# Summing the scan's states with identity matmuls, the convolution folded into the projection, GpSimd out of the loop

## The edit

The sum over the states becomes 16 accumulating fp32 matmuls of 512 columns per batch with the identity as weights, into a new PSUM bank `ps_y` (two per group), and ScalarE copies the sum out. The convolution's taps are multiplied into four copies of the projection's weights once; per batch 8 matmuls of 256 columns on shifted views of `xT` take the place of 2 matmuls and the convolution on VectorE. `u` is made by VectorE, the first columns of `decay` are zeroed once, and GpSimd has nothing left in the loop. `ps_z` is gone; z shares `ps_v`. VectorE's order per group goes from drive, scan, weigh to scan, drive of the next group, weigh. The diff, cut to its core:

```diff
@@ gpsimd
-            nc.gpsimd.memset(xp[:, :, :], 0.0).then_inc(consts_ready, 1)
+            nc.gpsimd.memset(xT[:, 0:TAPS - 1], 0.0).then_inc(consts_ready, 1)
+            nc.gpsimd.memset(decay[:, :, :, :, 0:1], 0.0).then_inc(consts_ready, 1)
...
-            def drive_input(b, p):
-            def add_states(b, g):
-            def turn(b, p, first, more):
...
-            turns(pool, turn)
@@ scalar
+            def conv_sigmoid(b):
...
+                for m in range(HALF):
+                    own.count(nc.scalar.activation(sig[:, m, :], ps_x[:, m, :], ACT.Exp, scale=-1.0, bias=vec[:, 5, m:m + 1]))
+            def keep_y(b):
+                wait_past(act, out_ps, b)
+                act.wait_ge(summed, (b + 1) * GROUPS)
+                nc.scalar.activation(y[:, :, :], ps_y[:, :, :], ACT.Copy).then_inc(y_ready, 1)
...
                 for g in range(GROUPS):
+                    if not first and g == 1:
+                        keep_y(b - 1)
                     decays(b, p, g)
...
                         if g == 1:
-                            keep_xz(b + 1)
-                        if g == 3:
                             conv_sigmoid(b + 1)
+                        if g == 2:
+                            gate_sigmoid(b + 1)
@@ tensor
             def project(b):
                 for m in range(HALF):
-                    mm = nc.tensor.matmul(ps_x[:, m, :], w_in[:, m * P:(m + 1) * P], xT[:, :], start=True, stop=True)
+                    for k in range(TAPS):
+                        mm = nc.tensor.matmul(ps_x[:, m, :], w_tap[:, k, m * P:(m + 1) * P], xT[:, k:k + S],
+                                              start=(k == 0), stop=(k == TAPS - 1))
...
+            def add_states(b, g):
+                pe.wait_ge(hc_ready, b * GROUPS + (g + 1))
+                if g == 0:
+                    wait_past(pe, y_ready, b)
+                for i in range(SG):
+                    mm = nc.tensor.matmul(ps_y[:, :, :], ident[:, :], hc[:, g % 2, i, :, :],
+                                          start=(g == 0 and i == 0), stop=(g == GROUPS - 1 and i == SG - 1))
+                mm.then_inc(summed, 1)
...
                 for g in range(GROUPS):
                     spread(b, p, g)
+                    if g:
+                        add_states(b, g - 1)
+                    elif not first:
+                        add_states(b - 1, GROUPS - 1)
@@ vector
-            def convolve(b):
...
+            for k in range(TAPS):
+                nc.vector.tensor_tensor(w_tap[:, k, :], w_in[:, 0:DI], conv_w[:, k, :], ALU.mult).then_inc(tap_ready, 1)
...
             def make_xc(b, p):
                 dve.wait_ge(conv_exp, b + 1)
-                dve.wait_ge(conv_ready, b + 1)
-                nc.vector.tensor_tensor(xc[p][:, :, :], conv[:, :, :], sig[:, :, :], ALU.mult).then_inc(xc_ready, 1)
+                for m in range(HALF):
+                    ins = nc.vector.scalar_tensor_tensor(out=xc[p][:, m, :], in0=ps_x[:, m, :], scalar=vec[:, 0, m:m + 1],
+                                                         in1=sig[:, m, :], op0=ALU.add, op1=ALU.mult)
...
+                nc.vector.tensor_tensor(u[p][:, :, :], dt[p][:, :, :], xc[p][:, :, :], ALU.mult).then_inc(u_ready, 1)
...
                 for g in range(GROUPS):
-                    group(b, p, g)
+                    scan_group(b, g)
+                    if g < GROUPS - 1:
+                        drive_group(b, p, g + 1)
+                    elif more:
+                        drive_group(b + 1, 1 - p, 0)
+                    weigh_group(b, g)
```

More of the change, by code:

```diff
@@ L201, in scan_stage @@
         w_out = c.sb("w_out", [P, HALF, D])
-        conv_w = c.sb("conv_w", [P, HALF, TAPS])
-        vec = c.sb("vec", [P, 5, HALF])
+        conv_w = c.sb("conv_w", [P, TAPS, DI])
+        w_tap = c.sb("w_tap", [P, TAPS, DI])
+        vec = c.sb("vec", [P, 6, HALF])
         a_neg = c.sb("a_neg", [P, NS])
@@ L209, in scan_stage @@
         xr = c.sb("xr", [P, TT, D])
-        xT = c.sb("xT", [P, S])
-        xp = c.sb("xp", [P, HALF, TAPS - 1 + S])
-        conv = c.sb("conv", [P, HALF, S])
+        xT = c.sb("xT", [P, TAPS - 1 + S])
         sig = c.sb("sig", [P, HALF, S])
@@ L226, in scan_stage @@
         hc = c.sb("hc", [P, 2, SG, HALF, S])
-        y2 = c.sb("y2", [P, SG, HALF, S])
         y = c.sb("y", [P, HALF, S])
@@ L237, in scan_stage @@
         ps_x = c.ps("ps_x", [P, HALF, S])
-        ps_z = c.ps("ps_z", [P, HALF, S])
         ps_v = c.ps("ps_v", [P, HALF, S])
+        ps_y = c.ps("ps_y", [P, HALF, S])
         ps_b = [c.ps(f"ps_b{i}", [P, SG, S]) for i in range(2)]
@@ L250, in scan_stage @@
         xz_ps = c.sem("xz_ps")
-        xp_sb = c.sem("xp_sb")
+        tap_ready = c.sem("tap_ready")
         z_exp = c.sem("z_exp")
-        conv_ready = c.sem("conv_ready")
         conv_exp = c.sem("conv_exp")
@@ L262, in scan_stage @@
         decay_exp = c.sem("decay_exp")
-        decay_cut = c.sem("decay_cut")
         b_ps = c.sem("b_ps")
@@ L290, in _ @@
             loads = [(w_in[:, :], T["w_in"]), (w_x[:, :, :], T["w_x"]), (w_dt[:, :, :], T["w_dt"]),
-                     (w_out[:, :, :], T["w_out"]), (conv_w[:, :, :], T["conv_w"]), (vec[:, :, :], T["scan_vec"]),
+                     (w_out[:, :, :], T["w_out"]), (conv_w[:, :, :], T["conv_w"]), (vec[:, 0:5, :], T["scan_vec"]),
                      (a_neg[:, :], T["a_log"])]
@@ L324, in _ @@
             nc.gpsimd.memset(pick32[:, :, :], 0.0).then_inc(consts_ready, 1)
-            nc.gpsimd.memset(xp[:, :, :], 0.0).then_inc(consts_ready, 1)
+            nc.gpsimd.memset(xT[:, 0:TAPS - 1], 0.0).then_inc(consts_ready, 1)
+            nc.gpsimd.memset(decay[:, :, :, :, 0:1], 0.0).then_inc(consts_ready, 1)
             nc.gpsimd.memset(mean_w[:, :], 1.0 / DI).then_inc(consts_ready, 1)
-            pool.wait_ge(consts_ready, 3)
+            pool.wait_ge(consts_ready, 4)
             nc.gpsimd.affine_select(out=pick32[:, :, :], in_=pick32[:, :, :], compare_op=ALU.not_equal, fill=1.0,
@@ L331, in _ @@
                 .then_inc(consts_ready, 1)
-            def drive_input(b, p):
-                hold(pool, dt_ready, b + 1)
-                nc.gpsimd.tensor_tensor(u[p][:, :, :], dt[p][:, :, :], xc[p][:, :, :], ALU.mult)\
-                    .then_inc(u_ready, 1)
-            def add_states(b, g):
[L341 to L350, removed]
-            def turn(b, p, first, more):
[L353 to L366, removed]
-            turns(pool, turn)
         @block.scalar
@@ L374, in _ @@
             nc.scalar.activation(a_neg[:, :], a_neg[:, :], ACT.Copy, scale=-1.0).then_inc(a_ready, 1)
-            act.wait_ge(a_ready, 1)
+            nc.scalar.activation(vec[:, 5, :], vec[:, 0, :], ACT.Copy, scale=-1.0).then_inc(a_ready, 1)
+            act.wait_ge(a_ready, 2)
+            act.wait_ge(consts_ready, 5)
             nc.scalar.preload_act_table_set("natural_log_exp_and_others")
@@ L380, in keep_x @@
                 act.wait_ge(xT_ps, b + 1)
-                nc.scalar.activation(xT[:, :], ps_v[:, 0, :], ACT.Copy).then_inc(xT_sb, 1)
+                nc.scalar.activation(xT[:, TAPS - 1:], ps_v[:, 0, :], ACT.Copy).then_inc(xT_sb, 1)
             def sigmoid(dst, ready):
@@ L386, in sigmoid, with gate_sigmoid @@
                 nc.scalar.activation(dst, dst, ACT.Exp, scale=-1.0).then_inc(ready, 1)
[L388 to L391, removed]
+            def gate_sigmoid(b):
                 wait_past(act, gate_ready, b)
                 act.wait_ge(xz_ps, 2 * b + 2)
-                own.link(nc.scalar.activation(gsig[:, :, :], ps_z[:, :, :], ACT.Exp, scale=-1.0))
+                own.link(nc.scalar.activation(gsig[:, :, :], ps_v[:, :, :], ACT.Exp, scale=-1.0))
                 sigmoid(gsig[:, :, :], z_exp)
@@ L398, in conv_sigmoid @@
                 wait_past(act, xc_ready, b)
-                act.wait_ge(conv_ready, b + 1)
-                own.link(nc.scalar.activation(sig[:, :, :], conv[:, :, :], ACT.Exp, scale=-1.0))
+                act.wait_ge(xz_ps, 2 * b + 1)
+                for m in range(HALF):
+                    own.count(nc.scalar.activation(sig[:, m, :], ps_x[:, m, :], ACT.Exp, scale=-1.0, bias=vec[:, 5, m:m + 1]))
+                own.settle()
                 sigmoid(sig[:, :, :], conv_exp)
+            def keep_y(b):
+                wait_past(act, out_ps, b)
+                act.wait_ge(summed, (b + 1) * GROUPS)
+                nc.scalar.activation(y[:, :, :], ps_y[:, :, :], ACT.Copy).then_inc(y_ready, 1)
             def softplus(b):
@@ L419, in decays @@
                     s = g * SG + i
-                    nc.scalar.activation(decay[:, g % 2, i, :, :], dt[p][:, :, :], ACT.Exp,
+                    nc.scalar.activation(decay[:, g % 2, i, :, 1:], dt[p][:, :, 1:], ACT.Exp,
                                          scale=a_neg[:, s:s + 1]).then_inc(decay_exp, 1)
@@ L461, in _ @@
             keep_x(0)
-            keep_xz(0)
             conv_sigmoid(0)
+            gate_sigmoid(0)
             softplus(0)
```

(67 more changed lines are left out.)

## The program it belongs to

```python
xz = jnp.einsum('btd,ed->bte', x, W_in)                  # 128 -> 2 * 256
xp, z = (xz[..., :D_INNER], xz[..., D_INNER:])
xc = lax.conv_general_dilated(jnp.transpose(xp, (0, 2, 1)), conv_w, window_strides=(1,),
        padding=[(D_CONV - 1, 0)], feature_group_count=D_INNER, ...) + conv_b[None, :, None]   # 4 taps, per channel
xc = _silu(jnp.transpose(xc, (0, 2, 1)))
ssm = jnp.einsum('bti,si->bts', xc, W_x)
Bp, Cp = (ssm[..., :D_STATE], ssm[..., D_STATE:])        # 16 states
dt = jax.nn.softplus(jnp.einsum('bti,oi->bto', xc, W_dt) + b_dt)
A = -jnp.exp(A_log)
def step(h, inp):
    x_t, b_t, c_t, dt_t = inp
    dA = jnp.exp(dt_t[..., None] * A)
    h = dA * h + dt_t[..., None] * b_t[:, None, :] * x_t[..., None]
    y_t = jnp.einsum('bds,bs->bd', h, c_t)
    return (h, y_t)
...
y = (y - mu) * lax.rsqrt(var + LN_EPS) * ln_g + ln_b
y = y + xc * D_param
y = y * _silu(z)
return jnp.einsum('bti,di->btd', y, W_out)
```

## Baseline

| what | value |
|---|---|
| time, median of 3 runs | 7811.01 us (7809.29 to 7812.06) |
| span of the profiled execution | 7804.0 us |
| first and last start of the scan (L630) | 36.1 and 1033.6 us |
| VectorE busy, 400 to 500 us | 90.83 us of 100 |
| TensorE busy, 400 to 500 us | 45.80 us of 100 |
| ScalarE, GpSimd busy, 400 to 500 us | 30.06, 34.46 us of 100 |
| granted TensorE clock, 400 to 500 us (1 is full speed) | 0.57 |
| TensorE busy and granted clock, slices 31 to 33 of 40 of the page | 90% or more, 0.9 or more |

### Profiler output for the unedited kernel

One profiled execution on the slowest core, in us unless ns is written; L12 is line 12 of the kernel. 1 busy time (PEld: TensorE's weight loads), 2 busy tenths in 40 slices (PEclk: granted clock), 3 DMA queues, 4 the chain that ended last, 5 costly groups with the idle time before them and its releaser, 6 DMA issues. The chain is left out here.

```text
span 7804.0 us, 104376 instructions
## 1 busy us (share of the span) xinstructions
PE 5942.7 (76%) x33834; PEld 4963.4 (64%) x33834; DVE 5059.6 (65%) x8716; ACT 2721.1 (35%) x7154; POOL 906.1 (12%) x500
## 2 busy tenths in 40 slices
PE   4444469986800016999999999999999999998698
PEld 3333358874700015887788778877887788787476
DVE  8999954443598974676667666766676667665312
ACT  3323234441100002444444444444444444443234
POOL 3333310000000750000000000000000000001000
PEclk6555579997955558999999999999999999998799
DMA  0000000003000001000000000000000000000000
GB/s 9 7 6 7 6 15 9 10 13 92 0 0 0 2 13 64 14 18 19 23 12 18 19 23 12 18 19 23 12 18 19 23 12 18 21 16 17 8 11 14
DMA packets 255483, 127.51 MB, mean 16 GB/s; under 512 B 143657, under 2 KB 248001, under 8 KB 252737
## 3 DMA queue, kind: packets, MB, share of 16 engines
q1 hardware_dynamic: 255041, 121.95, 5.7%
HBM read 71.19 MB, written 50.72 MB: 16 GB/s over the span
## 5 line engine op out<-in xcount | busy, mean ns | idle before, releaser
L2094 PE MATMUL cross_ps_u<-cross_pT,cross_cx 128*128 128x256 f32 (+1 forms) x6144 | 1416.3, 380 | 0.5 <-ACT cross_uT L2215 0.5
L2314 DVE COPY cross_pT<-cross_fill 128x512 f32<-128x512 f32 x1024 | 703.8, 687 | 847.4 <-PE cross_fill L2023 801.7
L2094 PEld LDWEIGHTS cross_ps_u<-cross_pT,cross_cx 128*128 128x128 f32 (+1 forms) x6144 | 1139.4, 190 | 146.9 <-ACT cross_uT L2215 0.9
L2337 DVE TENSOR_REDUCE cross_max<-cross_ring 128x1 f32<-128x512 f32 (+1 forms) x1536 | 1035.2, 678 | 257.1 <-PE cross_ring L2009 248.9
L2244 ACT ACTIVATE cross_prob<-cross_ring,cross_negmax 128x512 f32<-128x512 f32 (+1 forms) x1536 | 1024.5, 676 | 468.9 <-DVE cross_negmax L2340 465.7
L2023 PE MATMUL cross_fill<-const_ident,cross_prob 128*128 128x128 f32 (+1 forms) x6144 | 944.9, 276 | 133.7 <-ACT cross_prob L2244 83.2
L2023 PEld LDWEIGHTS cross_fill<-const_ident,cross_prob 128*128 128x128 f32 (+1 forms) x6144 | 734.7, 141 | 369.6 <-issue 122.7
L2009 PE MATMUL cross_ring<-cross_cTh,cross_qh 128*128 128x512 f32 (+1 forms) x1536 | 735.4, 479 | 36.1 <-DVEq L2159 19.6
L1630 PE MATMUL dout_ps<-dout_w,delta_o 128*128 x512 | 61.3, 282 | 791.9 <-DMA dout_w<-in_delta_out_dram 782.2
L2215 ACT ACTIVATE cross_pT<-cross_fill 128x384 f32<-128x384 f32 (+1 forms) x1024 | 336.0, 381 | 905.4 <-PE cross_fill L2023 904.1
L2009 PE MATMUL cross_ring<-cross_cTh,cross_ql 128*128 128x512 f32 (+1 forms) x1536 | 605.3, 394 | 0.0
(11 more groups left out here) (399 smaller groups left out, 10768.6 us busy)
## 6 DMA issues: line engine op xcount, KB each, us to landing
skew_rel_dram<-cross_ext SPq DMA_DIRECT2D x16, 1632.0 KB, 5.3
cross_cs<-in_ctx_dram SPq DMA_DIRECT2D x16, 704.0 KB
cross_rel<-skew_rel_dram SPq DMA_DIRECT2D x16, 616.0 KB, 4.7
skew_prob_dram<-cross_pcat SPq DMA_DIRECT2D x16, 616.0 KB, 5.5
ffn_w<-in_ffn_w_dram SPq DMA_DIRECT2D x32, 256.0 KB, 2.7
experts_w<-in_moe_w_dram SPq DMA_DIRECT2D x16, 256.0 KB, 2.9
dproj_wpad<-in_delta_w_dram SPq DMA_DIRECT2D x1, 3000.0 KB, 10.6
cross_pcat<-skew_prob_dram SPq DMA_DIRECT2D x16, 152.0 KB, 3.5
```

The source lines that it names most:

```text
L2094: mm = nc.tensor.matmul(ps_u[:, 0:S], cx[0:m, kt, :], pT[0:m, h % 2, kt, :], start=(kt == 0), stop=(kt == AT - 1), skip_group_check=True)
L2314: return nc.vector.tensor_copy(dst, src)
L2337: own.count(nc.vector.tensor_reduce(max3[:, n % 2, i:i + 1], ring[k % RING][:, 0:CHUNK[i]], AX, ALU.max))
```

## Measured

New time over old: 1.0079, so slower.

| kernel | time, median | against before |
|---|---|---|
| before | 7810.15 us (7807.32 to 7812.06, 4 runs) | |
| after | 7867.41 us (7864.21 to 7877.37, 4 runs) | 1.0079, 95% interval 1.0064 to 1.0093 |

The change makes the kernel 57 us slower. The forecast was 7765 us, and faster.

The account below looks back on a forecast made before the run. VectorE, busy for about 91 of 100 us, was taken to bound the stage; a batch falls from 62.8 to about 60 us (55 at the fast clock, 78 at the slow), 16 x 2.8 = 45 us less: 7765 us, range 7660 to 7890.

Parts of the forecast that it names:

- VectorE's own work: VectorE's instructions in the stage: alone it would need some 49 us a batch, where a batch took about 62.8.
- the wait for the zeroed column of the decays: VectorE's wait for the column of decay zeroed in each batch: its end gives 2 to 3 us a batch.
- the contention with GpSimd: VectorE's tensor_scalars and casts of B and C, slowed while GpSimd works: its end saves about 5 us beyond the convolution's 5.5.
- TensorE in the loop: Add and odd work queue ahead of the next spread; VectorE has one 2.29 us scan to cover; identity matmuls 2.0 or 3.8.
- The estimate at the fast clock: Longer of TensorE's and VectorE's work per group, plus 2.3 us for drive and weighing: 55 us a batch at fast clock.
- I expect about 0.8 ... That gives about 60 us.: TensorE, busy for 60 to 75%, is granted a clock of about 0.8, so a batch takes about 60 us.
- its own sum: The batch time from TensorE's and VectorE's work group by group: 55 us at the fast clock, 78 at the slow one.
- The way to slower that the prediction named: Gaps of some 2 us in every group keep the clock near 0.6: about 70 us a batch, 7925 us; slower 0.3.

## Looking back

### Why the prediction was wrong

**The main cause.** The change put TensorE between two steps of VectorE. In the new order VectorE wants the spread of B for the next group one scan, 2.28 us, after the weighing; but TensorE does its queue in order, and there the add of the states just weighed (3.46 us on average) and the odd jobs (projections and means of the batches before and after) come first. The drive waited 20.7 us a batch for that spread, and VectorE's relief was only 16.7. So a batch took 66.8 us where it took 62.8. With TensorE's queue reordered alone, the spread of B ahead of the add, the kernel took 7609.95 us where the change took 7867.41 and the wait was gone; with VectorE's order put back alone it took 7658.22 us, and the wait fell from 330.4 to 55.3 us in all. The clock rose in both, and the add fell to 2.70 us; but with the order of the change and an add of 2.15 us, 179.1 us of waiting stayed, so it isn't the clock alone.

**VectorE's own work: right, and some 3 us too cautious.** The forecast was 49 us a batch with the convolution, the wait for the zeroed column of the decays and the contention with GpSimd gone. The trace after has 46.1 us outside the wait, and the kernel with TensorE's queue reordered takes 50.5 us, with 5.2 us of waiting for ScalarE in it. The contention shows in instructions that the change leaves as they were: the tensor_scalar of the layernorm took 1389 ns on average with GpSimd in the loop and 342 without, the casts of B and C 2022 and 2274 ns and 281. The 1389 is a mean of two kinds: the shortest before took 340 ns, the longest 2452, and a GpSimd add takes about 2.36 us. No run put GpSimd back alone, but the trace before shows the wait itself, in a scan:

```profile
359.94 2.36 POOL L349 TENSOR_TENSOR scan_y<-scan_y,scan_hc 128x1024 f32<-128x1024 f32 x1
...
361.11 3.34 DVE L630 TENSOR_TENSOR_SCAN scan_h<-scan_decay,scan_drive 128x1024 f32<-128x1024 f32 x1
```

The scan starts while GpSimd's add runs and ends 2.15 us after the add's end at 362.30 us; alone it takes 2.29. The Trainium skill's page SBUF — State Buffer, section "SBUF: two separate sides", says that some of VectorE's instructions share a pair of ports with GpSimd under an exclusive lock and that the loser waits for the whole instruction; the numbers here agree with it.

**TensorE in the loop: the right mechanism.** The prediction said that the add and the odd work stand ahead of the spread, and put the two identity matmuls at 2.0 us at the fast clock and 3.8 at the slow one. The traces have 1.98 (in the kernel with the gap filled) and 3.78 (in the change).

**The estimate at the fast clock: some 2 us low.** The forecast was 55 us a batch. With the gap in which TensorE waits for the weighing filled by useless matmuls, at a granted clock of 0.97 and in the order of the change, a batch takes 57.2 us.

**The step that failed: "I expect about 0.8 ... That gives about 60 us."** The prediction read the granted clock off TensorE's busy share, and a batch off the clock. TensorE was busy for 74 to 76 of 100 us, at the top of the 60 to 75% that it assumed, and the granted clock came out at 0.71 to 0.74. With 0.73 for 0.8 its own sum, 55 us at full and 78 at half speed, gives 55 + 23 x (1 / 0.73 - 1) = 63.5 us, and so no gain; the batch took 66.8. Of the 3.3 us that are left, 2.2 may be the estimate at the fast clock, 55 where 57.2 was measured; the rest is not traced to a cause. The sum also took the clock as evenly spread over the work, which it was not. TensorE paused for about 2 us in a group while VectorE drove and weighed, and the add, the first work behind the pause, met the slow clock: its mean of 3.46 us lies (3.46 - 1.98) / (3.78 - 1.98) = 82% of the way to the slow figure. The spread of C at the end of the burst, for which nobody waits, took 294 ns a record between 272 and 410, so mostly at the fast clock. So the slow stretches lay mostly on the path, the chain of work for which the batch waits; of the fast ones, the spread of C lay beside it and the taps on it.

**The way to slower that the prediction named was the one that came.** It said that gaps of some 2 us in every group keep the clock down, and priced it at 70 us a batch and 7925 us; 66.8 us and 7867 us lie between that and the forecast. The forecast gave slower a chance of 0.3 in all. With the gap filled the kernel took 7713.87 us, 154 us less than the change, which has less work.

**What stays open.** Filling the gap was not tried together with the reordered queue, so the two gains can't be added up, and no run held the clock while the order changed. Why the clock falls is not settled by these runs: with TensorE's queue reordered, the add at 424.55 us took 1.98 us, the fast pace, though it stood behind a pause of 1.62 us.

### What to carry to other kernels

When work moves to an idle engine, don't compare its busy time with its idle time: look up what stands behind the new work in that engine's queue, and how long the engine that waits for it has something else to do. Here the place of the add against the spread was worth 257 us with the same matmuls, the higher clock that came with the new order included. Where a queue serves a loop, put what the next step waits for ahead of what only collects results; and don't price work on the path at a mean clock: look in the trace whether the work behind each pause of TensorE ran at the slow pace, as most of the adds did here.

### What the runs showed of the hardware

- More TensorE work made a kernel faster: two matmuls of 512 columns in a gap of about 2 us a group raised the granted clock from 0.73 to 0.97 and shortened the add from 3.46 to 2.15 us on average, and the time fell from 7867.41 to 7713.87 us. The Trainium skill's page TensorE: Matmul & The Clock Gate, Part 1, says that "the default state is throttled, and activity releases the throttle"; this run agrees.
- In the changed kernel TensorE was busy for 74 to 76 of 100 us, paused in every group, and was granted a clock of 0.71 to 0.74. In the timeline the passes before a pause took the fast pace (0.23 us per pass of 256 columns) and the add behind it, after 1.98 us, the slow pace (3.78 us).
- Even the scan was shortened by GpSimd's absence: its mean fell from 2406 to 2286 ns, its longest from 3417 to 2293. A scan that started during a GpSimd add ended about as long after the add as it takes alone.
